# Six of the first layer's adjacency tiles turned by VectorE flips and on-chip moves instead of TensorE, and three weight splits placed in the second layer's projections

**Profiler page.** How to read it: one execution, slowest core, us unless ns; L and a number is a source line. 1 busy time by engine, 2 the same in 40 slices (tenths; PEclk the granted TensorE clock), 3 DMA queues, 4 the chain that set the end, 5 groups by cost and what they waited for, 6 DMA issues and landing times. The chain is left out here.

```text
span 2287.1 us, 33826 instructions
## 1 busy us (share of the span) xinstructions
PE 2238.6 (98%) x12843; PEld 1144.0 (50%) x12843; DVE 1407.3 (62%) x2667; ACT 555.1 (24%) x741; POOL 162.2 (7%) x292
## 2 busy tenths in 40 slices
PE   7989999999999999999999999999999999999998
PEld 4545555555545555555544544555555544444443
DVE  5886666654777676776675566666666667333332
ACT  3873333222222122112223221222122123200000
POOL 0001101110000000000000000000000000011110
PEclk8999999999999999999999999999999999999999
DMA  9747877860444444444442233444444336144342
GB/s 366 293 173 270 308 268 271 293 208 1 130 124 119 119 119 126 126 117 126 114 146 96 94 104 111 118 120 126 122 122 121 106 116 198 39 139 149 143 144 78
DMA packets 121699, 346.81 MB, mean 152 GB/s; under 512 B 22150, under 2 KB 55942, under 8 KB 103528
## 3 DMA queue, kind: packets, MB, share of 16 engines
q1 hardware_dynamic: 106552, 296.45, 40.3%
q0 software_dynamic: 14288, 47.66, 6.2%
q10 hardware_dynamic: 768, 1.44, 0.3%
HBM read 209.32 MB, written 78.49 MB: 126 GB/s over the span
## 5 line engine op out<-in xcount | busy, mean ns | idle before, releaser
L1011 PE MATMUL bank<-v,pT 128*128 128x512 f16 x5248 | 1160.0, 379 | 8.9 <-DVE pT L1506 8.5
L1011 PEld LDWEIGHTS bank<-v,pT 128*128 128x128 f16 x5248 | 511.3, 98 | 594.0 <-issue 12.8
L880 PE MATMUL bank<-xT,qT 128*128 128x512 f16 x3024 | 590.9, 354 | 0.0
L880 PEld LDWEIGHTS bank<-xT,qT 128*128 128x128 f16 x3024 | 279.5, 98 | 297.6 <-issue 2.4
L1154 ACT ACTIVATE pT<-columns 128x1408 f16<-128x1408 f32 x80 | 109.9, 1377 | 559.1 <-DMA columns<-blocks 559.1
L849 PE MATMUL bank<-w,xT 128*128 128x512 f16 x1056 | 231.4, 379 | 2.0 <-ACT v L1128 1.2
L1217 ACT ACTIVATE arow<-arow,negmax,const 128x2708 f32<-128x2708 f32 x42 | 111.0, 2644 | 363.5 <-DVE negmax L1657 192.2
L1436 DVE STREAM_TRANSPOSE blocks<-arow 128x2688 f32<-128x2688 f32 x40 | 119.1, 2978 | 120.6 <-ACT arow L1217 120.6
L849 PEld LDWEIGHTS bank<-w,xT 128*128 128x128 f16 x1056 | 102.5, 98 | 126.8 <-issue 5.8
L1639 DVE TENSOR_REDUCE cmax<-arow 128x1 f32<-128x512 f32 x252 | 151.5, 615 | 2.5
L1515 DVE SCALAR_TENSOR_TENSOR pT<-bank,ascale,pT 128x512 f16<-128x512 f32 x132 | 87.9, 678 | 93.0 <-ACT pT L1175 92.5
(11 more groups left out here) (225 smaller groups left out, 1374.5 us busy)
## 6 DMA issues: line engine op xcount, KB each, us to landing
arow<-in_adj SPq DMA_DIRECT2D x67, 1354.0 KB, 15.7
columns<-blocks SPq DMA_DIRECT2D x624, 88.0 KB, 2.1
turned_adjacency<-pT SPq DMA_DIRECT2D x22, 1376.0 KB, 6.1
pT<-turned_adjacency SPq DMA_DIRECT2D x22, 1376.0 KB, 5.8
x_rows<-xn POOLq DMA_DIRECT2D x66, 256.0 KB, 2.4
x_turned<-xt SPq DMA_DIRECT2D x264, 64.0 KB, 4.6
xr<-x_rows POOLq DMA_DIRECT2D x66, 256.0 KB, 3.1
blocks<-x_turned SPq DMA_DIRECT2D x46, 256.0 KB, 5.0
```

What stands on the lines that cost most here:

```text
L880: last = nc.tensor.matmul(b[:, 0:w], qT[:, s, qh, k, :], xT[:, xh, k, 512 * c:512 * c + w], start=(n == 0), stop=(n == 3 * KD - 1))
L1011: last = nc.tensor.matmul(out_bank[s][:, :], pT[:, s, ph * TILES + k, :], v16[:, k, vh, :], start=(k == 0 and ph + vh == 0), stop=(k == TI ...
```

**Starting point.**

| what | value |
|---|---|
| median of 3 runs | 2291.08 us (2289.27 to 2291.81) |
| the profiled execution | 2288.69 us, span 2287.1 us |
| TensorE (PE) busy | 2238.6 us, 98% |
| TensorE weight loads (PEld) busy | 1144.0 us, 50% |
| VectorE (DVE) busy | 1407.3 us, 62% |
| ScalarE (ACT) busy | 555.1 us, 24% |
| GpSimd (POOL) busy | 162.2 us, 7% |
| DMA | 346.81 MB, mean 152 GB/s |

**Reference program.**

```python
def layernorm(x, eps=1e-5):
    m = jnp.mean(x, axis=-1, keepdims=True)
    v = jnp.var(x, axis=-1, keepdims=True)
    return (x - m) / jnp.sqrt(v + eps)

def L0(x, adj, W, b):                      # x 2708 x 512, adj 2708 x 2708, W 512 x 512
    dis = (adj.sum(axis=1) + 1e-8) ** (-0.5)
    return (dis[:, None] * adj * dis[None, :]) @ x @ W.T + b

def L1(H, A, W_Q, W_K, W_V):
    scores = (H @ W_Q) @ (H @ W_K).T * A / jnp.sqrt(512)
    return jax.nn.softmax(scores, axis=1) @ (H @ W_V)

def L2(x, adj, Wq, bq, Wk, bk, Wv, bv):
    q, k, v = x @ Wq.T + bq, x @ Wk.T + bk, x @ Wv.T + bv
    return jax.nn.softmax(q @ k.T / jnp.sqrt(512) + adj + adj, axis=-1) @ v

def L3(x, adj, deg, W, b):
    dinv = jax.lax.rsqrt(deg)
    return jax.nn.relu(((dinv * (adj + jnp.eye(2708)) * dinv) @ x + x) @ W + b)

def reference(x, adj, ...):                # all float32
    deg = jnp.maximum((adj != 0).sum(-1), 1.0)
    x = layernorm(x + L0(x, adj, ...))
    x = layernorm(x + L1(x, adj, ...))
    x = layernorm(x + L2(x, adj, ...))
    return layernorm(x + L3(x, adj, deg[:, None], ...))
```

**Modification.** In layer 0 the tiles 9, 11, 13, 15, 17 and 19 take the route of the inner tiles of layers 1 and 2: flip, 32 moves, split from `columns`. The flip of such a tile comes two tiles ahead, the split one tile ahead. The loads of `arow` are placed anew among SyncE's transfers, and the ring of turned x tiles coming back for layer 1 shrinks from five slots in `blocks` to two in `qT`. Only M1 and V1 remain as units; M2, V2 and V3 are loaded after layer 0, and measured, scaled, split and stored during layer 1's projections. In layers 1 and 2 the short tile's partial sums are copied out at the start of the second tile (`take_parts`), with its `update` two chunks later. The diff, cut to its core:

```diff
-UNITS = 5
+UNITS = 2
...
+LATE_LARGEST, LATE_SCALE, LATE_SPLIT = 7, 12, 13
...
+FLIPPED_FIRST = tuple(range(9, TILES - 1, 2))
...
+        late_whole = [pT_whole[:, 0:KD * D], pT_whole[:, PT_HALF:PT_HALF + KD * D], blocks_flat[:, 0:KD * D]]
+        late_halves = [columns_halves, late_whole[0].bitcast(F16).rearrange("p (h n) -> p h n", h=2), columns_halves]
...
+            return 2 if l == 1 else X_RING
...
+            if l == 1:
+                return qT[:, r, :, :, :].rearrange("p h k n -> p (h k n)").bitcast(F32)
...
-        UNIT_ORDER = (M1, M2, V1, V2, V3)
+        UNIT_ORDER = (M1, V1)
+        LATE = (M2, V2, V3)
...
-        first_halves = w16[:, :, :, :].rearrange("p h k n -> p h (k n)")
+        unit_halves = w16[:, :, :, :].rearrange("p h k n -> p h (k n)")
...
+            def late_load(i):
+
+                if i < 2:
+                    sp.wait_ge(used, TILES - 1 + i)
+                    sp.wait_ge(kept[i], 16 * TILES // 2)
+                    sp.dma_start(late_whole[i], parked_dram[PARKED[LATE[i]]]).then_inc(late_in[i], 16)
+                    return
+                for h in range(2):
+                    sp.wait_ge(moved[h], inner_before(1) * MOVED)
+                sp.dma_start(late_whole[i].rearrange("p (k n) -> p k n", k=KD), w3.rearrange("(k p) n -> p k n", p=P))\
+                    .then_inc(late_in[i], 16)
...
+            def late_store(i):
+
+                sp.wait_ge(late_lo, i + 1)
+                sp.dma_start(split_dram[STORED[LATE[i]]].rearrange("p (h n) -> p h n", h=2), late_halves[i]).then_inc(late_stored[i], 16)
...
+                        if t + 2 in FLIPPED_FIRST:
+                            move(0, t + 2, s)
+                        if ahead_free and t + 3 < TILES:
+                            load(0, t + 3, 1 - s)
                         if t >= 2:
                             fetch_turned(1, t - 2)
+                        if t + 2 in FLIPPED_FIRST:
+                            load(0, t + 3, 1 - s)
                         if not first:
                             store_turned(0, t - 1, 1 - s)
-                        if not is_tail(t) and not first:
+                        if t + 2 in FLIPPED_FIRST:
                             keep(t + 1, 1 - s)
+                        elif not is_tail(t) and not first:
+                            keep(t + 1, 1 - s)
+                            if t + 3 < TILES and not ahead_free:
+                                load(0, t + 3, 1 - s)
...
+                    for i in (2, 0, 1):
+                        late_load(i)
+                    for i in range(3):
+                        late_store(i)
...
-                    if is_attention[l] and not is_end(t):
+                    if is_attention[l] and not is_end(t) or l == 0 and t in FLIPPED_FIRST:
                         for h in range(2):
                             pe.wait_ge(half_lo[h], inner(l, t) + 1)
                     if l == 3:
                         pe.wait_ge(kept_in[s], per_slot(0, t, s))
                     for g in range(CHUNKS):
                         if l == 0:
-                            if not is_tail(t):
+                            if not is_tail(t) and t + 1 not in FLIPPED_FIRST:
                                 turn_group(t + 1, 1 - s, g)
-                            pe.wait_ge(group_lo, CHUNKS * t + g + 1)
+                            if t not in FLIPPED_FIRST:
+                                pe.wait_ge(group_lo, nth_group(0, t, g) + 1)
...
+            def late_high(i):
+
+                act.wait_ge(late_scaled, 1)
+                for h in range(2):
+                    act.wait_ge(half_lo[h], inner_before(1))
+                if i == 1:
+                    act.wait_ge(late_lo, 1)
+                if i == 2:
+                    act.wait_ge(late_stored[0], 16)
+                which = LATE[i]
+                nc.scalar.activation(late_halves[i][:, 0, :], late_whole[i], ACT.Copy, scale=scale[:, which:which + 1]).then_inc(late_hi, 1)
 
...
+                    if l == 0:
+                        act.wait_ge(kept[s], per_slot(0, t, s) - 16)
                     for h in range(2):
                         act.wait_ge(moved[h], (inner(l, t) + 1) * MOVED)
-                        nc.scalar.activation(half_of_pT(s, h), columns[:, 2 * h:2 * h + 2, :, :], ACT.Copy, scale=2.0 ** P_BITS)\
+                        nc.scalar.activation(half_of_pT(s, h), columns[:, 2 * h:2 * h + 2, :, :], ACT.Copy,
+                                             scale=2.0 ** P_BITS if l else ascale[:, 0:1])\
                             .then_inc(half_hi[h], 1)
 
...
-                    if l == 0 and not is_tail(t):
+                    if l == 0 and t + 1 in FLIPPED_FIRST:
+                        split_hi_of(t + 1, 1 - s)
+                    elif l == 0 and not is_tail(t):
                         copy_tail(t + 1, 1 - s)
                         for g in range(CHUNKS):
...
+            def late_largest(i):
+
+                dve.wait_ge(late_in[i], 16)
...
+                if i == 2:
+                    biggest.then_inc(late_set, 1)
+
+            def late_scales():
+
+                dve.wait_ge(late_all, 1)
+                for i, which in enumerate(LATE):
+                    one = slice(which, which + 1)
+                    powers(late_bound[:, i:i + 1], scale[:, one], inv[:, one], M_TOP if which == M2 else W_TOP)
+                    if which == M2:
+                        step(nc.vector.tensor_scalar(vq[:, 0:KD], vq[:, 0:KD], scale[:, one], 2.0 ** -9, ALU.mult, ALU.mult))
+                dve.drain().then_inc(late_scaled, 1)
+
+            def late_low(i):
+
+                dve.wait_ge(late_hi, i + 1)
+                which = LATE[i]
+                nc.vector.scalar_tensor_tensor(late_halves[i][:, 1, :], late_whole[i], scale[:, which:which + 1],
+                                               late_halves[i][:, 0, :], ALU.mult, ALU.subtract).then_inc(late_lo, 1)
 
             def unit_scale(u):
...
             def flip(l, t, s):
 
                 n = inner(l, t)
-                dve.wait_ge(exps_done, (l - 1) * TILES + t + 1)
+                if l:
+                    dve.wait_ge(exps_done, (l - 1) * TILES + t + 1)
+                else:
+                    dve.wait_ge(a_in[s], a_loaded(0, t, s))
                 for h in range(2):
                     at_least(dve, moved[h], n * MOVED)
...
 
+                    factor = 2.0 ** P_BITS if l else ascale[:, 0:1]
                     for h in halves_:
                         dve.wait_ge(half_hi[h], inner(l, t) + 1)
                         for i in (2 * h, 2 * h + 1):
                             rows_i = slice(i * SQ, (i + 1) * SQ)
-                            nc.vector.scalar_tensor_tensor(pT[:, s, TILES:BLOCKS, rows_i], columns[:, i, 0:TILES - 1, :], 2.0 ** P_BITS,
+                            nc.vector.scalar_tensor_tensor(pT[:, s, TILES:BLOCKS, rows_i], columns[:, i, 0:TILES - 1, :], factor,
                                                            pT[:, s, 0:TILES - 1, rows_i], ALU.mult, ALU.subtract)
                         both = slice(2 * h * SQ, (2 * h + 2) * SQ)
                         third = pT[64:96, s, TILES - 1, both].rearrange("p (i n) -> p i n", i=2)
-                        nc.vector.scalar_tensor_tensor(third, columns[64:96, 2 * h:2 * h + 2, TILES - 1, :], 2.0 ** P_BITS, third,
+                        nc.vector.scalar_tensor_tensor(third, columns[64:96, 2 * h:2 * h + 2, TILES - 1, :],
...
+                def take_parts(l=l):
+
+                    dve.wait_ge(used, l * TILES + 1)
+                    nc.vector.tensor_copy(upd[:, :], out_bank[0][:, :]).then_inc(parts_taken, 1)
+
...
-                        nc.vector.tensor_copy(upd[:, :], acc).then_inc(parts_taken, 1)
-                        if l == 1:
-                            nonzero(t + 2, s)
+                        if not is_attention[l]:
+                            nc.vector.tensor_copy(upd[:, :], acc).then_inc(parts_taken, 1)
...
-                            if c == 0 and not first:
+                            second = isinstance(t, int) and t == 1
+                            if c == 0 and second:
+                                take_parts()
+                                if l == 1:
+                                    nonzero(2, 0)
+                            elif c == 0 and not first:
                                 update(t - 1, 1 - s)
...
+                            if second and c == 2:
+                                update(0, 0)
                             if not first:
-                                if c == 3:
+                                if c == (4 if second else 3):
                                     normalise(t - 1, 1 - s)
-                                if c == 4:
+                                if c == (5 if second else 4):
...
-                        if l == 0 and not is_tail(t):
+                        if l == 0 and t + 2 in FLIPPED_FIRST and g == (0 if t in FLIPPED_FIRST else 2):
```

(75 more changed lines are left out.)

22 lines of the change are left out of this document (9 added, 13 removed).

**Effect.** Run time stayed within half a per cent, down by 0.19%.

The changed kernel takes 2284.51 us (median of 22 runs, 2280.96 to 2288.85) where the kernel before takes 2289.28 us (22 runs beside it, 2286.72 to 2292.5): 4.8 us less, ratio 0.9981 with a 95% interval of 0.9975 to 0.9987. The direction was forecast, the size was not: 14 us were expected. The time still lies inside the range of 2271 to 2286 us that was given. The profiled execution took 2284.0 us.

The account below looks back on a forecast made before the run. TensorE, always busy, was taken to bound layer 0; 14.5 us of transposes spared, perhaps about 1 us each in layers 1 and 2, less 1 to 2 us of stalls: about 14 us off 2291, 2276.5 us, range 2271 to 2286.

Parts of the forecast that it names:

- What TensorE is spared: Layer 0: 132 block transposes leave TensorE at 0.11 us each, 2.42 us a flipped tile, 14.5 us for six.
- VectorE has room for the flips: Layer 0: VectorE gets 9.8 us per flipped tile for six group splits of about 0.75 us, and has room.
- Some stalls, 1 to 2 us in all: Layer 0: added moves on already busy transfers make TensorE wait somewhat, 1 to 2 us in all.
- About 1 us: Layers 1 and 2: copying the short tile's sums earlier may save about 1 us in each.
- The late weight splits are free: Layer 1's projections: three weight splits move there, TensorE keeps its six-bank lead over VectorE, no loss expected.

**Why the direction was right and the size three times too large.**

The changed kernel took 2284.5 us where the one before took 2289.3, 4.8 us less, and 14 were forecast. The main cause: the flips take 14.4 us of work off TensorE, but a late first round of flip, moves and loads, with slow repeats behind it, gave back 8.2 us in layer 0, of which 7.0 us is one wait and its clock loss, and the new order of VectorE's work at the second tile of layers 1 and 2 cost another 4 to 5 us.

**What TensorE is spared: right.** I took 0.11 us for a block transpose, 14.5 us for 132 of them, on an engine that was always busy. A pair of tiles went from 32.43 to 30.03 us, 14.4 us for six flipped tiles. Less the 8.2 us below, layer 0 became 6.2 us shorter.

**VectorE has room for the flips: right.** It was busy 17.9 and 19.7 us of 30 in two stretches of the changed kernel, and five of the six pairs kept or nearly kept TensorE's pace.

**"Some stalls, 1 to 2 us in all": mis-sized, 8.2 us in the trace.** This is the first of the two steps that failed. I saw that SyncE's order and the transfers were the doubtful part, and priced it too low. The parts:

- At the first flipped tile SyncE asks for tile 9's rows behind a kept tile, VectorE waits 5.15 us for them, the moves hold the queue 10.2 us, and tile 10's rows are asked for after that. TensorE waited 4.0 us. Asking for tile 10's rows before the moves gained nothing (2284.6 us): TensorE then waited 4.77 us, until tile 9's split was done.
- The wait is followed by half the granted clock for about 6 us, another 2.9 us. The prediction's sum had no clock loss behind a wait.
- Flip, moves, load of the even tile, kept tile, load of the odd tile and next flip form a chain that repeats. With tile 9's rows asked for first the long stall was gone, yet the kernel gained only 2.2 us (2282.3 us): the chain took 31.1 us a round against TensorE's 30.03 us, and five of six pairs lost 0.3 to 1.6 us. With the odd tile's load taken out of the chain as well, the flips waited for no rows and all five later pairs took 30.03 us, though the first lost 7.8 us and the kernel took 2285.8 us. No kernel was run that has neither loss.

**"About 1 us" a layer from copying the short tile's sums earlier: wrong in sign, and the second step that failed.** With the old order at the second tile of layers 1 and 2 put back, the kernel took 2279.5 us (four runs), 5.0 us less than the changed one. Without flips the same edit took it from 2294.4 to 2290.2 us. Before, VectorE did the short tile's update while it would have waited for ScalarE's split anyway; it had 2.30 us of wait left at that place. Now it waits 4.43 us there and does the update later, on the way to the row maximum. The next exponential starts 2.3 us later in layer 1 and 3.0 us later in layer 2, the next flip and moves with it, and TensorE waits 0.95 us in layer 1 (none before) and 1.86 us in layer 2 (0.83 before). The traces show most of the 4 to 5 us. From layer 1's first projection to layer 2's took 711.2 to 711.3 us in the three traces with the old order and 712.3 to 713.1 in the five with the new, on average 1.4 us more. From there to the fourth tile's product with V it was 171.4 to 173.4 us and 173.7 to 176.9, on average 2.4 us more, though the clock varies there from execution to execution.

**The late weight splits are free: right as far as the runs resolve.** Layer 1's projections take 60.3 us before and after. Without flips and with the old second tile the kernel took 2290.2 us, ratio 1.0008 with an interval of 0.9998 to 1.0018, which leaves room for a cost of up to 4 us.

**A gain that the prediction did not have.** With everything else of the change but no flips the kernel took 2294.4 us, so the flips brought 9.9 us, more than the 6.2 us of layer 0. About 3 us more lie in layer 2: from its fourth to its eighteenth tile the three kernels without flips took 427.6 to 428.0 us and the five with flips 424.3 to 424.7 us. Without the flips a tile's moved squares reached ScalarE 2.1 to 2.4 us later, and TensorE waited 1.4 to 1.9 us. Why is open; as far as the forecast goes, this part is luck.

In the two profiled executions the sum closes: 14.4 us spared, less 8.2 in layer 0, 1.1 in layer 1, 2.8 in layer 2 up to the fourth tile and 0.5 before layer 0's tile 2, plus 2.9 in the rest of layer 2, leaves 4.7 us. Of the 2.8 us, 1.0 us is the longer wait at the tile after the second one, and 1.7 us are slower matmuls behind a wait of 2.9 us that both kernels have; that part varies from execution to execution.

**What to carry to other kernels.**

When work leaves the bound engine for a route over several queues, write that route out as a cycle, with every transfer that its in-order queue puts between, and compare its length with the bound engine's new period, and price the first round by itself. Removing a wait from the first round gives back little if the cycle is longer than the period. And before moving small work on a side engine, see whether it filled a gap: what was free there is on the path a few lines later.

**What the runs showed of the hardware that I had not expected.**

- A wait of 3.8 to 4.8 us of TensorE in layer 0 was followed by half the granted clock in all four traces that have one, and cost 1.5 to 3.2 us beyond its own length (what the pair of tiles lost, less the wait).
- A wait of 2.9 us at the second tile of layer 2 is in all eight traces, but its after-effect is not the same: the 64 matmuls behind it took 13.97 us in two of them (the kernel before is one), 15.47 to 15.66 us in four (the changed kernel is one) and 16.87 to 16.88 us in two. So a wait of this length sometimes cost up to 2.9 us more, and sometimes nothing:

```profile
1316.27 13.97 PE L1011 MATMUL bank<-v,pT 128*128 128x512 f16 x64 [2.89 <-DVE pT L1506]
```

```profile
1311.72 15.66 PE L1081 MATMUL bank<-v,pT 128*128 128x512 f16 x64 [2.94 <-DVE pT L1624]
```

  The Trainium skill's page "TensorE: Matmul & The Clock Gate", part 1, says of the start of a kernel that the number of slow matmuls varies from run to run; these traces show the like behind a wait in the middle of one. That this is a part of the spread of 2281 to 2289 us is not shown.
- A load of 1.35 MB issued just before the moves of tile 9 lengthened their hold on SyncE's queue only from 10.4 to 11.3 us, but delayed the squares: with the flip at 274.5 us and no such load ScalarE could split tile 9's first half at 286.4 us, and with the flip at 275.0 us and the load at 293.4 us.
